# Router products of all rows ahead of the shared expert, and the places right behind the choice

**Trace summary.** The page is one execution under the profiler, slowest core; times in us unless marked ns, Lnnn a source line. Parts: engine busy times, 40 slices in busy tenths (PEclk is TensorE's granted clock), DMA queues, the critical chain, the costliest instruction groups (busy, mean ns, idle before and its releaser), DMA issues.

```text
span 756.4 us, 10734 instructions
## 1 busy us (share of the span) xinstructions
PE 475.7 (63%) x3474; PEld 329.3 (44%) x3474; DVE 460.9 (61%) x1076; ACT 277.6 (37%) x541; POOL 258.1 (34%) x310
## 2 busy tenths in 40 slices
PE   1288677886477696069995465246878688490006
PEld 1165567863254366059995235112433233240006
DVE  1294899864386533024443878467868772476984
ACT  1125100003494331025563101013656577168544
POOL 1520254351267207725443222642223201007700
PEclk9567999899597889569998767556999999696558
DMA  6480000000451301161112400222222200000001
GB/s 158 122 118 0 1 0 0 0 1 1 141 166 31 111 1 50 52 155 37 37 37 92 100 1 0 75 71 69 75 80 67 75 6 3 0 0 0 0 0 56
DMA packets 44957, 37.66 MB, mean 50 GB/s; under 512 B 5766, under 2 KB 39882, under 8 KB 44906
## 3 DMA queue, kind: packets, MB, share of 16 engines
q1 hardware_dynamic: 42122, 32.15, 15.8%
q0 software_dynamic: 2784, 4.88, 2.1%
HBM read 24.22 MB, written 11.54 MB: 47 GB/s over the span
## 4 chain that ended last, share of the span: by engine, by line
PE 29%; DVE 13%; DMA 10%; POOL 9%; ACT 7%; issue 6%; SPq 4%; ACTq 0%; DVEq 0%; POOLq 0%
PE PS L864 5%; PE PS L872 4%; POOL xs_dram L568 4%; DMA parts_dram<-qk_parts 3%; PE PS L1744 3%; DMA k_st<-parts_dram 3%; SPq L1408 2%; DMA q_st<-max_rows 2%; SPq L1409 2%; PE PS L783 2%; PE PS L1626 2%; PE PS L1752 2%; PE PS L1615 1%; ACT pt L1779 1%; DVE big L1972 1%
## 5 line engine op out<-in xcount | busy, mean ns | idle before, releaser
L1922 DVE TENSOR_REDUCE neg_max<-PS 128x4 f32<-128x1024 f32 x64 | 76.5, 1222 | 25.1 <-PE PS L1590 24.4
L1779 ACT ACTIVATE pt<-PS 128x1024 f32<-128x1024 f32 x64 | 65.5, 1024 | 45.9 <-PE PS L1615 45.8
L1020 ACT ACTIVATE hid<-PS,b1T 128x128 f32<-128x128 f32 x156 | 44.6, 367 | 75.6 <-PE PS L864 75.6
L488 POOL TENSOR_TENSOR qs<-state,qT 128x1024 f32<-128x1024 f32 x16 | 38.0, 2386 | 84.0 <-DVE state L1102 67.2
L1102 DVE TENSOR_TENSOR_SCAN state<-rhoT,upd 128x256 f32<-128x256 f32 x64 | 54.8, 916 | 1.2
L593 POOL DMA_INDIRECT y_dram<-hid,xs x39 | 37.4, 958 | 47.9 <-DVE hid L1301 45.4
L670 PE MATMUL PS<-wo_rep,qs 128*128 128x128 f32 x256 | 38.0, 319 | 19.2 <-POOL qs L488 19.2
L670 PEld LDWEIGHTS PS<-wo_rep,qs 128*128 128x128 f32 x256 | 36.7, 233 | 22.2 <-issue 22.2
L568 POOL DMA_INDIRECT xs_dram<-wq_pair,pos_u x32 | 31.3, 978 | 39.3 <-DVE pos_u L1249 30.0
L324 DVE TENSOR_SCALAR xnw<-X,mv,rstd 128x128 f32<-128x128 f32 x80 | 27.0, 403 | 27.6 <-POOL rstd L356 21.2
L864 PE MATMUL PS<-hid 128*128 128x128 f32 x312 | 43.5, 285 | 0.1
(11 more groups left out here) (340 smaller groups left out, 1156.4 us busy)
## 6 DMA issues: line engine op xcount, KB each, us to landing
max_bc<-max_dram SPq DMA_DIRECT2D x8, 512.0 KB, 4.0
parts_dram<-qk_parts SPq DMA_DIRECT2D x8, 384.0 KB, 2.9
xs_dram<-pad_rows SPq DMA_DIRECT2D x4, 645.0 KB, 11.9
w2a<-in_L_ffn_We SPq DMA_DIRECT2D x8, 256.0 KB, 5.3
w1a<-in_L_ffn_We SPq DMA_DIRECT2D x1, 2048.0 KB, 8.9
y_tok<-y_dram SPq DMA_DIRECT2D x4, 512.0 KB, 5.6
xs<-xs_dram SPq DMA_DIRECT2D x2, 838.5 KB, 9.4
q_st<-parts_dram SPq DMA_DIRECT2D x16, 96.0 KB
```

Of the source, the lines that this page charges most:

```text
L488: pool.tensor_tensor(qs[g][:], state[g][:], qT[:, ds(b * T, T)].unsqueeze(1).broadcast_to([P, HALF, T]), ALU.mult).then_inc(s1[f"qs{g}"], 1)
L1020: act.activation(hid2[i % 2][:, k, :], PS[:, i % 2, ts(k, P)], ACT.Silu, bias=b1T[:, ds(now + k, 1)]).then_inc(s3["t_hid"], 1)
L1779: act.activation(pt[n % NPB][:], PS[:, 4:6, :].rearrange("p h (n t) -> p h n t", t=T), ACT.Exp).then_inc(s5["exp_ready"], 1)
L1922: dve.tensor_reduce(neg_max[:, :, :, g].rearrange("p n h -> p h n"), PS[:, ts(f % 2, HG), :].rearrange("p h (n t) -> p h n t", t=T), axis= ...
```

**Starting point.**

| | before |
|---|---|
| time, median of 3 runs | 760.82 us (757.37 to 765.23) |
| time of the profiled execution | 758.19 us |
| its span | 756.4 us |
| TensorE matmuls busy | 475.7 us (63%) |
| VectorE busy | 460.9 us (61%) |
| ScalarE busy | 277.6 us (37%) |
| GpSimd busy | 258.1 us (34%) |
| indirect transfers of the rows, L568 | 32, 31.3 us busy |
| mean granted TensorE clock | 0.801 of full speed |

**Task.**

```python
xf = x.reshape(-1, Cc)                       # 2048 x 128, after a layer norm
logits = jax.nn.relu(xf @ Wr1 + br1) @ Wr2 + br2      # 8 experts
gates = jax.nn.softmax(logits, axis=-1)
tg, ti = jax.lax.top_k(gates, K)             # K = 2
tg = jax.nn.softmax(tg / K, axis=-1)
out = jax.nn.silu(xf @ Ws1 + bs1) @ Ws2 + bs2         # shared expert, I = 512
for e in range(E):
    h = jax.nn.silu(xf @ We1[e] + be1[e]) @ We2[e] + be2[e]
    w = jnp.sum(tg * (ti == e), axis=-1)
    out = out + w[:, None] * h
```

**Change tried.** The router's products of the third and fourth quarter move ahead of the shared expert's first products (`up(0)`), and the rank products follow right behind `up(0)`. The rank products are written into unused columns of the logits' PSUM bank instead of bank 7. On VectorE the places are worked out straight after the choice, ahead of all four additions of the shared expert, and the third quarter's rows are normalized ahead of the fourth quarter's statistics. On GpSimd the eight small memsets of `prio` come earlier. The wait of `down(1)` is now for the step of `positions` that has read the last of the rank products.

```diff
--- before.py
+++ after.py
@@ -85,7 +85,7 @@
         max_dram = nc.dram_tensor("max_dram", [R, T], F32).ap()
         NEG = -1e30
         TOK, NUM = (0, 1), (6, 5)
-        LOGIT, DOWN = (6, 5), (4, 5)
+        LOGIT, RANK, DOWN = (6, 5), (6, 5), (4, 5)
         V_STEP = 13
         SBANK = (2, 3, 4, 7)
 
@@ -546,15 +546,15 @@
                     pool.memset(r1T[i][NR:, :], 1.0).then_inc(s3["ones_ready"], 1)
                 pool.wait_ge(s3["ones_ready"], 2)
                 root(4)
+                for e in range(E):
+                    pool.memset(prio[:, e:e + 1], float(E - e)).then_inc(s3["prio_set"], 1)
+                pool.wait_ge(s3["prio_set"], E)
                 ln_pool(pool, s3, 1)
                 root(5)
                 root(6)
                 root(7)
                 ln_pool(pool, s3, 2)
                 ln_pool(pool, s3, 3)
-                for e in range(E):
-                    pool.memset(prio[:, e:e + 1], float(E - e)).then_inc(s3["prio_set"], 1)
-                pool.wait_ge(s3["prio_set"], E)
                 xr_bits = xr.bitcast(I32)
                 ids = [0]
 
@@ -788,7 +788,7 @@
                     else:
                         pe.wait_ge(s3["r1_ready"], NCH)
                         if c:
-                            pe.wait_ge(s3["route"], 2)
+                            pe.wait_ge(s3["route"], POS_STEP[0] - 3)
                     pe.wait_ge(s3["hid_ready"], IC * c + IC)
                     for j in range(TPC):
                         for k in range(IC):
@@ -798,15 +798,12 @@
 
 
                 def ranks(g):
-                    if g:
-                        pe.wait_ge(s3["route"], TILE_STEP * (g - 1) + 27)
-                    else:
+                    if g == 0:
                         pe.wait_ge(s3["consts"], 3)
-                        pe.wait_ge(s3["xnT_ready"], NCH)
                     pe.wait_ge(s3["route"], TILE_STEP * g + HOT_STEP)
                     flat = hot[:].rearrange("p n e -> p (n e)")
-                    pe.matmul(PS[:, 7, 0:NN * E], tri[:], flat, start=True, stop=True)
-                    pe.matmul(PS[:, 7, NN * E:2 * NN * E], ones_sq[:], flat, start=True, stop=True).then_inc(s3["rank_ps"], 1)
+                    pe.matmul(PS[:, RANK[g], 2 * P:2 * P + NN * E], tri[:], flat, start=True, stop=True)
+                    pe.matmul(PS[:, RANK[g], 3 * P:3 * P + NN * E], ones_sq[:], flat, start=True, stop=True).then_inc(s3["rank_ps"], 1)
 
                 turn_num(B - 2)
                 turn_x(0)
@@ -819,17 +816,17 @@
                 route_in(1)
                 route_out(1)
                 pe.wait_ge(shared_in, 32)
-                up(0)
                 turn_x(2)
                 route_in(2)
                 turn_x(3)
                 route_out(2)
                 route_in(3)
                 route_out(3)
+                up(0)
+                ranks(0)
                 up(1)
                 down(0)
                 up(2)
-                ranks(0)
                 down(1)
                 up(3)
                 down(2)
@@ -1230,11 +1227,11 @@
 
                     dve.wait_ge(s3["consts"], 4)
                     dve.wait_ge(s3["rank_ps"], g + 1)
-                    got = PS[:, 7, 0:NN * E].rearrange("p (n e) -> p n e", e=E)
+                    got = PS[:, RANK[g], 2 * P:2 * P + NN * E].rearrange("p (n e) -> p n e", e=E)
                     row = lambda t: t[:].rearrange("p e n -> p (e n)")
                     wide = lambda t: t[:].unsqueeze(2).broadcast_to([P, E, NN])
                     tiles = ts(g, GTI)
-                    step(dve.tensor_copy(tot[:], PS[:, 7, NN * E:2 * NN * E].rearrange("p (n e) -> p e n", e=E)))
+                    step(dve.tensor_copy(tot[:], PS[:, RANK[g], 3 * P:3 * P + NN * E].rearrange("p (n e) -> p e n", e=E)))
                     step(dve.tensor_tensor_scan(row(inc), row(keep), row(tot), 0.0, ALU.mult, ALU.add))
                     step(dve.tensor_scalar(pad_t[:], inc[:, :, NN - 1], 1.0 / P, (P / 2 - 0.5) / P, ALU.mult, ALU.add))
                     step(dve.tensor_scalar(pad_t[:], pad_t[:], ROUND, ROUND, ALU.add, ALU.subtract))
@@ -1262,14 +1259,13 @@
                 scale_add(B - 2)
                 stats3(2)
                 scale_add(B - 1)
+                ln_rows(dve, s3, 2, xr)
                 stats3(3)
-                ln_rows(dve, s3, 2, xr)
                 ln_rows(dve, s3, 3, xr)
                 logits_top(0)
                 choose(0)
-                add_shared(0)
                 positions(0)
-                for c in range(1, NCH):
+                for c in range(NCH):
                     add_shared(c)
                 for c in range(NCH):
                     dve.wait_ge(s2["v_ps"], c + 1)
```

**Predicted.** The prediction took VectorE to be bound by waits, the end hanging on the places. About 10.8 us from the removed wait plus 1.2 us from the router's end made 12.0 us: 760.8 - 12.0 = 748.8 us, range 744.5 to 753.5.

**Outcome.** The edit saved 1.2% of the run time.

| | before | after |
|---|---|---|
| time, median of 20 runs each | 763.30 us (756.85 to 765.59) | 753.14 us (747.05 to 757.20) |
| ratio | | 0.9879 (95% interval 0.9853 to 0.9905) |
| time of the profiled execution | 758.19 us | 752.29 us |
| its span | 756.4 us | 750.5 us |

The account below looks back on a forecast made before the run.

Parts of the forecast that it names:

- The removed wait: VectorE, between choice and places: the 11.63 us wait goes, less under 1 us of rank products; returns about 10.8 us.
- The router's end: Before VectorE's logits: third quarter's round, about 2.1 us, leaves, a normalization, about 1 us, enters; estimate 1.2 us earlier.
- The strongest way to a slower kernel: Expert tiles: TensorE rests 12 us less; at clock 0.80 they take 16 us more, kernel about 765 us.
- The shared expert's work fits into the idle time: TensorE before the expert tiles: the rest moves behind the ranks, fits into the idle 31.80 us; some 20 us stay.

Follow-up runs that it names:

- the filler: Three extra products of 512 columns, read by nobody, put in TensorE's idle time, against the changed kernel; 750.59 us, ratio 0.9845 to the kernel before.

**Why the prediction was right in direction and too large.**

**What was forecast and measured.** The forecast was 12.0 us off a time of 760.8 us, so 748.8 us, with a range of 744.5 to 753.5 us. Measured were 753.14 us, just inside the upper end of that range, and a ratio of 0.9879, which is 9.2 us (7.3 to 11.2). Of the 4.3 us between 748.8 and 753.14, 2.5 are the time of the kernel before, which over 20 runs has a median of 763.3 us; the other 1.8 are a gain forecast too large (12.0 us against 10.2 between the medians).

**The main cause of the measured outcome.** Before, VectorE had the choice of experts done but began on the places 11.63 us later; with the change it begins 0.96 us later. Two things held it: VectorE had to add the shared expert's first quarter first, which waited for TensorE's down products, and the rank products stood behind two blocks of up products and one of down products on TensorE. Behind the places hangs a chain that needs nothing of the shared expert: 32 row transfers on GpSimd, the load of the sorted rows, the first expert tile. It kept its length (4.45 + 45.41 us after, 4.45 + 45.32 us before) and moved forward as a whole, by 9.46 us at the first row sent. That needs both parts. With only the first addition of the shared expert put back ahead of the places, VectorE stood 7.94 us before that addition and the kernel took 762.62 us (ratio 1.0001); with only the rank products put back behind the third quarter's up products, it stood 11.16 us before the ranks and the kernel took 761.32 us (0.9968, interval 0.9932 to 1.0004). With both in place and the router's old order restored, 751.85 us (0.9863), so the gain does not come from the new router order.

**The removed wait: right.** The prediction took 11.63 us less under 1 us of rank products, about 10.8 us. It was 10.67 us. That the first shared products (5.29 us) would end during the choice (6.05 us) held: the rank products started 0.15 us after the choice.

**The router's end: wrong, and this is the step that failed.** The prediction let VectorE's start on the logits come 1.2 us earlier: the third quarter's round of router work, some 2.1 us, left the way of the last rows, and a normalization, some 1 us, came into it. The turn of the last rows did come 1.50 us earlier (5.12 us after the last addition to X instead of 6.62). But from there to VectorE's first step it took 7.51 us instead of 4.80, so VectorE started 1.21 us later. The sum had no term for this stretch. It left the router's products at the durations they had behind 5.30 us of dense work, 1.05 us for each group of them. Moving that work away took the clock with it: over the 12 us that hold the last two quarters' router products the granted clock was 0.50 instead of 0.92, and a group took 1.9 us. With three unread products put into the idle time, and the router's order unchanged, the clock over the same stretch was 0.86, the time from the last turn to VectorE's start 4.76 us, and the first row went out 21.35 us after the last addition to X. By the trace that is 12.2 us ahead of the kernel before, about the 12.0 us of the forecast; the time, 750.59 us (ratio 0.9845, interval 0.9784 to 0.9906), is not told apart from that of the changed kernel. With the router's old order restored instead, VectorE started where it did before the change (11.43 us against 11.42 us after the last addition to X). Term by term, 10.67 us less 1.21 us is the 9.46 us that the trace shows.

The Trainium skill, "TensorE: Matmul & The Clock Gate", Part 1 (The HAM clock gate), describes a gate that passes half or all of the clock's pulses depending on how busy the array has been recently. By that rule, work that looks like a mere obstacle ahead of a chain may be what brings its clock up; the trace agrees, with 1.05 us a group behind 5.30 us of products and 1.9 us behind 3.17 us of idleness.

**The strongest way to a slower kernel: did not come.** It was feared that the expert tiles would lose their clock, with TensorE resting for less time ahead of them. It rested 21.47 us instead of 31.80, and the tiles ran at 0.97 over 80 us instead of 0.96; from the first tile to the load of the results it took 81.87 us against 82.38. Nothing was given back there. The clock was lost at another place and after more rest, not less: in the router's chain, behind 3.17 us of idleness.

**The shared expert's work fits into the idle time: right.** It now ends later and still leaves TensorE idle for 21.47 us; the prediction said some 20 us.

**What to carry to other kernels.**

Look for the one result that a long serial chain hangs on, and check on each engine what stands in front of it in program order. Two waits that lie side by side must both go: here neither one alone gave a time clear of the noise (ratios 1.0001 and 0.9968, against 0.9879 for both).

Before moving a block of products away from in front of a latency chain, ask what clock the chain's products will then have. Price them at the rows of products that follow idleness, not at those they had behind the block.

**What the runs showed of the hardware that was not expected.**

**A lost clock can cost more than a better queue position returns.** Taking 5.30 us of products off the way moved the last turn 1.50 us forward and made the stretch behind it, up to VectorE's first step on the logits, 2.71 us longer.

**The clock differs from execution to execution in code that no change touched.** ScalarE's `k_norm` step, about 60 us into the span, came at these times before and after the change:

```profile
62.28 0.38 ACT L904 ACTIVATE k_norm<-PS 128x256 f32<-128x256 f32 x1 [2.39 <-PE PS L622]
```

```profile
67.43 0.38 ACT L901 ACTIVATE k_norm<-PS 128x256 f32<-128x256 f32 x1 [2.39 <-PE PS L622]
```

The window ahead of it shows the granted clock, again before and after:

```profile
40.00:62.00 22.00, 18.94 (x84) 14.14 (x84) 15.11 (x33) 7.30 (x13) 3.08 (x6) 0.66 0.62 83
```

```profile
40.00:62.00 22.00, 20.53 (x68) 14.90 (x68) 15.21 (x33) 5.05 (x10) 3.14 (x6) 0.50 0.60 83
```

The same 126 products of TensorE run ahead of the step, the clock over the window is 0.66 in one and 0.50 in the other, and the step comes 5.15 us later; the whole stage under study then starts 5.06 us later. Two of the experiments, whose code is the same up to here, show both levels again: with the rank products put back, the step came at 62.69 us at a clock of 0.66, with the first addition put back at 67.62 us at 0.50. With the old router order and with the filler it came at 64.22 and 65.02 us, both at 0.58. This shift has about half the size of the gain, which is why the two profiled spans (756.4 and 750.5 us) differ by only 5.9 us: 9.37 us gained by the first expert tile, 5.06 us lost ahead of the stage, and 1.59 us fewer from that tile to the end. No run set this clock on purpose: that it makes the delay is read from the windows, not shown, and what makes it fall in one execution and not in another was not tried. The Trainium skill, "TensorE: Matmul & The Clock Gate", Part 1 (The HAM clock gate), calls the warm-up "run-variable"; the moments of this step (62.28 to 67.62 us over the eight traces) fit that.
